# Gathered rows of three steps are held on chip instead of two

### Which function is being tuned?

```python
h = relu(layernorm(x))                       # 6250 x 256
out = x + gat(h, src, dst, edge_attr)

def gat(h, src, dst, edge_attr):             # edge_attr 206250 x 128
    h = h @ Wn.T + bn
    e = edge_attr @ We.T + be
    a = leaky_relu(sum((h[src] + e) * attn, -1), 0.01)   # one score an edge
    a = exp(a - segment_max(a, dst)[dst])
    a = a / (segment_sum(a, dst)[dst] + 1e-16)
    return relu(segment_sum(h[src] * a[:, None], dst))
```

### What does the change do?

The buffer `rows` gets room for three steps instead of two, each with its own pair of semaphores. The gathers of step k now wait until step k-3 has been multiplied. Nothing else is altered: the `src_idx` buffer, which holds the indices of four steps, keeps its size.

```diff
@@ -20,6 +20,7 @@
 ABREAST = P // QUARTER
 DEEP = QUARTER // PITCH
 RING = 10
+STEPS_HELD = 3
 PAIRS = 6
 MARGIN = 32.0
 ROW_PAD = 2
@@ -412,7 +413,7 @@
                     if q + 2 < len(PARTS):
                         deviation(q + 2)
 
-        rows = main_sb("rows", [P, 2 * TILES, ROW])
+        rows = main_sb("rows", [P, STEPS_HELD * TILES, ROW])
         attr = main_sb("attr", [P, 3, HALF, DE])
         src_idx = main_sb("src_idx", [P, 4, TILES], I32)
         dense_src = main_sb("dense_src", [P, TILES], I32)
@@ -447,7 +448,7 @@
 
         attr_in = [sem(f"attr_in{s}") for s in range(3)]
         src_in = [sem(f"src_in{s}") for s in range(4)]
-        rows_in = [sem(f"rows_in{s}") for s in range(4)]
+        rows_in = [sem(f"rows_in{s}") for s in range(2 * STEPS_HELD)]
         dense_src_in = sem("dense_src_in")
         src_wide_in = sem("src_wide_in")
         xh_in = [sem(f"xh_in{s}") for s in range(2)]
@@ -565,7 +566,7 @@
 
             def rows_landed(k, h):
 
-                return 16 * sum(len(plan.half(plan.gathered[j], h)) for j in range(k % 2, k + 1, 2))
+                return 16 * sum(len(plan.half(plan.gathered[j], h)) for j in range(k % STEPS_HELD, k + 1, STEPS_HELD))
 
             @block.sync
             def _(sp):
@@ -573,7 +574,7 @@
                     s = k % 4
                     if k >= 4:
                         for h in range(2):
-                            sp.wait_ge(rows_in[2 * (k % 2) + h], rows_landed(k - 4, h))
+                            sp.wait_ge(rows_in[2 * ((k - 4) % STEPS_HELD) + h], rows_landed(k - 4, h))
                     t = plan.gathered[k] * TILES
                     sp.dma_start(src_idx[:, s, :], src_cols[:, t:t + TILES]).then_inc(src_in[s], 16)
 
@@ -644,13 +645,13 @@
             def _(pool):
                 for k, g in enumerate(plan.gathered):
                     pool.wait_ge(src_in[k % 4], 16 * (k // 4 + 1))
-                    if k >= 2:
-                        pool.wait_ge(multiplied, k - 1)
+                    if k >= STEPS_HELD:
+                        pool.wait_ge(multiplied, k - STEPS_HELD + 1)
                     for h in range(2):
                         for i in plan.half(g, h):
-                            pool.indirect_dma_start(rows[:, (k % 2) * TILES + i, :], None, table,
+                            pool.indirect_dma_start(rows[:, (k % STEPS_HELD) * TILES + i, :], None, table,
                                                     bass.IndirectOffsetOnAxis(ap=src_idx[:, k % 4, i:i + 1], axis=0)
-                                                    ).then_inc(rows_in[2 * (k % 2) + h], 16)
+                                                    ).then_inc(rows_in[2 * (k % STEPS_HELD) + h], 16)
 
             @block.vector
             def _(dve):
@@ -695,8 +696,8 @@
                 def gathered_masked(k):
                     g = plan.gathered[k]
                     for h in range(2):
-                        dve.wait_ge(rows_in[2 * (k % 2) + h], rows_landed(k, h))
-                    first = (k % 2) * TILES
+                        dve.wait_ge(rows_in[2 * (k % STEPS_HELD) + h], rows_landed(k, h))
+                    first = (k % STEPS_HELD) * TILES
                     scores(g, k % 2, rows[:, first:first + plan.count(g), SCORE])
 
                 def maximum(g):
@@ -984,7 +985,7 @@
                             if i < n:
                                 at = a * DEEP * (QUARTER + PITCH) + deep * QUARTER
                                 mm = pe.matmul(t_sum[a * QUARTER:(a + 1) * QUARTER, :], weights[:, at:at + QUARTER],
-                                               rows[:, (k % 2) * TILES + i, 0:D + 1], start=(deep == 0),
+                                               rows[:, (k % STEPS_HELD) * TILES + i, 0:D + 1], start=(deep == 0),
                                                stop=(deep == DEEP - 1 or i == n - 1))
                     mm.then_inc(multiplied, 1)
 
```

### What did one profiled run look like?

The page is one execution under the profiler, slowest core; times in us unless marked ns, Lnnn a source line. Parts: engine busy times, 40 slices in busy tenths (PEclk is TensorE's granted clock), DMA queues, the critical chain, the costliest instruction groups (busy, mean ns, idle before and its releaser), DMA issues.

```text
span 1794.5 us, 26862 instructions
## 1 busy us (share of the span) xinstructions
PE 1338.3 (75%) x7455; PEld 947.3 (53%) x7455; DVE 1269.8 (71%) x6461; ACT 522.9 (29%) x1185; POOL 1180.7 (66%) x1246
## 2 busy tenths in 40 slices
PE   0135887887887877877877987887887887787775
PEld 0023654664654654654655764654665565574553
DVE  7466777777667677687686678677777777768744
ACT  4112233233233232242242332333233233233211
POOL 0477766767667657667667766767767767766771
PEclk9957999998889999999999989999999999999996
DMA  7666766666566656656656756766666666666651
GB/s 234 210 177 179 196 182 174 192 182 194 165 175 179 185 166 178 191 162 177 202 151 179 213 162 176 210 183 181 193 186 190 181 185 190 183 191 173 179 159 32
DMA packets 318179, 322.93 MB, mean 180 GB/s; under 512 B 40232, under 2 KB 272464, under 8 KB 318032
## 3 DMA queue, kind: packets, MB, share of 16 engines
q0 software_dynamic: 58944, 162.29, 32.6%
q1 hardware_dynamic: 259088, 158.93, 30.4%
HBM read 308.27 MB, written 12.85 MB: 179 GB/s over the span
## 4 chain that ended last, share of the span: by engine, by line
PE 36%; DVE 24%; POOL 18%; issue 13%; DMA 3%; ACT 2%; DVEq 0%; POOLq 0%
POOL rows L651 18%; PE t_built L1009 12%; PE t_dense_sum L1021 11%; DVE attr L663 6%; DVE keyed L783 4%; PE t_rows_sum L986 3%; DMA rows<-row_table,src_idx 3%; PE t_picked L998 3%; PE t_block L1044 2%; DVE low_hot L781 2%; DVE block_masked L803 2%; DVE block_max L807 2%; DVE choose L833 2%; DVE block_masked L794 1%; PE t_block L1059 1%
## 5 line engine op out<-in xcount | busy, mean ns | idle before, releaser
L651 POOL DMA_INDIRECT rows<-row_table,src_idx x1228 | 1176.6, 958 | 575.9 <-issue 356.3
L1021 PE MATMUL t_dense_sum<-t_rows,built 128*128 128x257 f32 x2352 | 555.1, 387 | 0.6 <-issue 0.6
L1021 PEld LDWEIGHTS t_dense_sum<-t_rows,built 128*128 128x128 f32 x2352 | 442.2, 194 | 68.7 <-issue 7.4
L663 DVE CUSTOM_DVE_ANT_0 attr<-attr,beside 128x128 f32<-128x128 f32 x1612 | 341.4, 283 | 13.4 <-DMA attr<-in_edge_attr 13.3
L1009 PE MATMUL t_built<-keyed,low_hot 128*128 128x343 f32 x768 | 333.0, 575 | 13.2 <-ACT built L1182 6.2
L1182 ACT COPY built<-t_built 128x343 f32<-128x343 f32 x384 | 168.8, 445 | 264.3 <-PE t_built L1009 256.6
L1009 PEld LDWEIGHTS t_built<-keyed,low_hot 128*128 128x128 f32 x768 | 161.3, 236 | 155.3 <-DVE keyed L783 75.2
L783 DVE TENSOR_TENSOR keyed<-high_pick,beside 128x343 f32<-128x343 f32 x384 | 193.0, 503 | 0.0
L1148 ACT ACTIVATE weights<-masked 128x128 f32<-128x128 f32 (+1 forms) x77 | 23.8, 309 | 497.3 <-DVE masked L721 497.2
L781 DVE TENSOR_SCALAR low_hot<-beside,split 128x128 f32<-128x128 f32 x384 | 133.3, 347 | 41.0 <-PE t_built L1009 38.0
L986 PE MATMUL t_rows_sum<-rows,weights 128*32 128x257 f32 x2456 | 155.8, 395 | 1.5 <-ACT weights L1148 1.5
(11 more groups left out here) (111 smaller groups left out, 1279.6 us busy)
## 6 DMA issues: line engine op xcount, KB each, us to landing
attr<-in_edge_attr SPq DMA_DIRECT2D x201, 512.0 KB, 5.8
src_wide<-in_src_rows SPq DMA_DIRECT2D x48, 512.0 KB, 5.6
rows<-row_table,src_idx POOLq DMA_INDIRECT x1228
x_here<-in_x SPq DMA_DIRECT2D x48, 128.0 KB, 5.6
out<-gained SPq DMA_DIRECT2D x48, 128.0 KB
row_table<-t_rows SPq DMA_DIRECT2D x4, 903.0 KB
t_rows<-in_x SPq DMA_DIRECT2D x4, 896.0 KB, 11.5
row_table<-t_rows SPq DMA_DIRECT2D x2, 1032.0 KB
```

The lines of the kernel that those rows point to most:

```text
L651: pool.indirect_dma_start(rows[:, (k % 2) * TILES + i, :], None, table, bass.IndirectOffsetOnAxis(ap=src_idx[:, k % 4, i:i + 1], axis=0)). ...
L663: last = nc.vector.tensor_tensor_reduce(attr[:, s, j, :], attr[:, s, j, :], v_bc, 1.0, 0.0, ALU.mult, ALU.add, attr_dot[:, place, t:t + 1])
L1021: mm = pe.matmul(t_dense[0:SLOTS, :], built[:, j, :], t_rows[:, j, 0:D + 1], start=(j == 0), stop=(j == BLOCKS - 1))
```

### How fast was the old version?

| | |
|---|---|
| time, median of 3 runs | 1804.49 us (1789.88 to 1807.34) |
| the profiled execution's own time | 1796.32 us |
| its span | 1794.5 us |
| TensorE busy | 1338.3 us, 75% |
| VectorE busy | 1269.8 us, 71% |
| GpSimd busy | 1180.7 us, 66%, with 1228 gathers |
| ScalarE busy | 522.9 us, 29% |
| the chain that ended last, by engine | TensorE 36%, VectorE 24%, GpSimd 18%, issue 13%, DMA 3% |

### Faster or slower?

Faster: a run takes 3.5% less time than it did.

The kernel with three steps of rows takes 1736.67 us (1736.26 to 1739.94, 4 runs), against 1802.39 us for the kernel before in the same comparison: a ratio of 0.9649, 95% interval 0.9598 to 0.9701, some 66 us. The spans of the two profiled executions differ by 60.1 us (1794.5 and 1734.4).

The account below looks back on a forecast made before the run. The prediction took the kernel as bound by GpSimd's gathers and TensorE's matmuls in alternation, with VectorE's row waits on the path; 1804 less 56 us of waits and some 5 us following gives 1743 us, range 1705 to 1786 us.

Parts of the forecast that it names:

- The reading that GpSimd's idle time is not the gain: GpSimd's 156.5 us idle for t_rows_sum matmuls, 200 to 1740 us: using it alone ends nothing earlier; floor 60 us per three steps.
- The pace forecast: After the change the in-order exchange between TensorE and VectorE sets the pace, about 64 to 65 us for three steps.
- The sum: Time saved over the whole kernel: 56 us of row waits plus some 5 us, 1804 - 61 = 1743 us.
- every microsecond of VectorE's row wait: VectorE's waits for rows ahead of its score sum should vanish: 47.5 + 8.3 = 56 us.
- The added term: Some 5 us for what follows from the earlier start, as part of TensorE's 93.2 us mask wait is VectorE's earlier work.
- the danger that the prediction named: TensorE, packed closer, gets a lower clock; longer matmuls take back 56 us and 10 more: 1814 us; no separate chance given.

### Why was the prediction right, and where the wait was not the gain?

**The main cause.** VectorE waited for gathered rows, and these waits stood on the path: the gathers of a step could not start before the step two back was multiplied, and so came too late. Between 200 and 1740 us there were 25 such waits, 23 of them (39.9 us) ahead of the score sum of the first step of each three. With three steps held they are gone, 47.5 us in this stretch and 8.3 us in the last 55 us, against 60.1 us between the spans of the two profiles and 66 us between the medians (1802.4 to 1736.7 us). Loosening the gathers of the first steps alone gave 1748.1 us where the kernel before had 1797.9; loosening those of the third steps alone gave 1803.0 us; the third step's room without the looser tie gave 1802.5 us. Leaving out all gathers after the third step gave a ratio of 0.9652, the full change 0.9649: within half a per cent nothing of the wait is left to be had.

**The reading that GpSimd's idle time is not the gain was right.** GpSimd waited 158.8 us for the matmuls in the whole execution, by the timeline some 94 us of it ahead of the first step of each three and some 60 us ahead of the third. The change took 92 us of the 158.8, and the time fell by 60 to 66. In the run where only third steps were loosened, the idle time merely moved to the next first step. What counts is the other end of the link: who waits for the rows, and is on the path.

**The pace forecast was right.** A cycle of three steps was to take 64 to 65 us once the rows were there. Steps 36 to 39 and 39 to 42 took 64.35 and 64.90 us (68.17 and 66.37 before).

**The sum was 61 us; its total came out, in part by luck.** It took every microsecond of VectorE's row wait as a microsecond of time, 56 us, and added 5 us for what follows from VectorE's earlier start. The added term is not found as a wait: TensorE's wait for the mask fell from 93.2 to 48.3 us, 44.9 us, which is no more than the 47.5 us of row wait in the same stretch. And the sum had no term for what did happen beside it: TensorE needed 1315.1 us for its 7455 matmuls in place of 1338.3. These 23 us come and go with the row waits of the first steps. TensorE was busy for 1338.3 to 1341.7 us in the kernel before, in the one with the third step's room alone and in the one with only third steps loosened, and for 1315.1 to 1317.0 us in the full change, with half a step of lead, with only first steps loosened and with the later gathers left out. They are not needed for a gain: with two steps held and the 512 KB loads of indices for the dense groups (`src_wide`) left out, TensorE was busy for 1338.2 us and the profiled execution was still 24.4 us shorter (1794.5 to 1770.1). How the 60 us divide between the waits and the shorter matmuls is not shown. From the score sum of step 6 to that of step 75 the row waits were 51.8 us and 60.8 us were gained; behind it the kernel after took 1.7 us more than the kernel before (51.9 and 50.2 us), although a wait of 2.6 us had stood there.

In single places the waits and the gain part further, as two stretches show, each three cycles of the same steps. The kernel before, steps 27 to 36 and 48 to 57 (us, then PE, PEld, DVE, ACT, POOL busy, granted clock, DMA share, GB/s):

```profile
691.85:896.72 204.87, 159.53 (x906) 114.19 (x906) 146.53 (x749) 60.89 (x138) 137.48 (x145) 0.95 0.62 179
1163.25:1357.80 194.55, 157.36 (x906) 111.64 (x906) 146.39 (x751) 61.03 (x138) 136.37 (x145) 0.97 0.66 188
```

The kernel after, the same steps:

```profile
666.09:861.18 195.09, 156.86 (x906) 112.49 (x906) 146.59 (x749) 61.15 (x138) 137.16 (x145) 0.97 0.64 188
1117.74:1312.18 194.44, 161.40 (x906) 114.64 (x906) 145.95 (x751) 61.05 (x138) 137.29 (x144) 0.94 0.65 189
```

In the first stretch the row waits were 2.8 to 2.9 us a cycle, 8.5 us together, and 9.8 us were gained; TensorE's busy time fell by 2.7 us, at a clock of 0.97 in place of 0.95. There blocks of nodes are finished in the first and second steps and none in the third, and the third step is done early: from its score sum to the next one, that of step 36, it is 22.8 us before (873.94 to 896.72) and 20.0 us after (841.18 to 861.18). In the second stretch the row waits were 0.6 to 1.1 us a cycle, and 0.1 us was gained: TensorE's wait for the mask fell by 3.1 us (8.1 to 5.0), while its busy time rose by 4.0 us, at a mean granted clock of 0.94 of the full 2.4 GHz in place of 0.97. The two waits for the mask, before and after:

```profile
PE t_max L965 <- DVE masked L692: 8.1, 3, 2.8
```

```profile
PE t_max L966 <- DVE masked L693: 5.0, 3, 1.7
```

The kernel with only first steps loosened had no row wait in these steps either, and a clock between the two:

```profile
1118.80:1312.19 193.39, 159.68 (x906) 113.05 (x906) 145.94 (x750) 61.17 (x138) 138.70 (x145) 0.96 0.65 189
```

It took 1.1 us less than the kernel after, with 1.7 us less of TensorE's busy time. That is the danger that the prediction named, a lower clock that takes the gain back, and it showed in this stretch; over the whole execution it went the other way, with a clock of 0.931 after and 0.918 before. Why it fell in this stretch is not shown.

**What the prediction did not see: part of the wait is late landing.** The last gather of step 36 in the kernel before:

```profile
891.26 1.01 POOL L651 DMA_INDIRECT rows<-row_table,src_idx  x1 [0.30 <-issue]
```

It is done on GpSimd at 892.27, but VectorE gets its rows at 896.72; loads of edge attributes, of x and of 512 KB of indices (`src_wide`) are issued from 885.84 to 890.73. The Trainium skill, Perfetto Trace Analysis, section "DMA Instruction — SWDGE (GPSIMD)", says that the end that the profile gives such an instruction is that of descriptor generation and not of the data's movement; the trace agrees, with 4.45 us between the two here. With the `src_wide` loads left out and still two steps held, the kernel took 1774.2 us against 1794.4 us, and the row waits from 200 us up to step 72 fell from 41.3 to 21.4 us, although the gathers ended no earlier against the steps around them. So the wait had two parts, the late start of the gathers and their late landing; about half of it went with this one stream of loads, and a lead of more gathers covers both parts. Without these loads those of the edge attributes behind them can also go out earlier; which of the two lets the rows land sooner is not shown.

### What carries over to other kernels?

Before deepening a buffer, ask for the consumer's wait and not for the producer's idle time: find at which step of the repeating cycle the consumer stands, and price only that. A lead of less than a whole step can be enough: here the consumer's longest wait was 6.2 us between 200 and 1740 us, and half a step of lead, 8 gathers or 10 us, gave 1737.0 us, as much as a whole step within half a per cent; rows that never have to be fetched gave 1732.3 us. A sum over the waits leaves out what the other engines do meanwhile (here TensorE's matmuls became 23 us shorter), so a total that comes out is no proof of its terms. A copy of the loop with the transfers left out tells at once how much such a change can ever bring.

### What was unexpected on the hardware?

- Gathers landed 4.45 us after GpSimd was done with them when loads of some 512 KB each were issued beside the last of them, and with two steps held 1% of the kernel's time hung on one such stream of loads.
- The share of an engine in the chain that ended last does not rank kernels. GpSimd has 18% in the kernel before, 6% in the kernel with three steps held, and 22% in the one where only first steps were loosened, which is 50 us faster than before:

```profile
PE 30%; DVE 26%; POOL 22%; issue 13%; DMA 4%; ACT 2%; DVEq 0%; POOLq 0%
```

- TensorE's granted clock in stretches of the same matmuls lay between 0.94 and 0.97, and 4.0 us of busy time in 194 us went with that, more than the 3.1 us of wait that the change removed there.
- The same 7455 matmuls took TensorE 1338 to 1342 us in the four kernels in which VectorE still waited for rows at 11 to 23 of the first steps 6 to 72, and 1315 to 1317 us in the four in which it waited at 2 of them at most.
